# One layer of graph attention and a mixture of experts: the second normalisation split behind tile 7, the choice of experts in two parts, four places for turned rows

## The chip, the cores and the metric

The kernel runs on one core of a Trainium2 chip. The metric is the device time of one execution in microseconds, as the median of several runs. Before the change it is 1055.54 us (3 runs, 1054.88 to 1056.02).

The core has a matrix engine (TensorE, PE in the profile, with its weight loads as PEld), a vector engine (VectorE, DVE), an activation engine (ScalarE, ACT), GpSimd (POOL), and SyncE (SP), which here only issues transfers. Each engine runs its own list of instructions in order, and waits on semaphores for the others. Sixteen DMA engines carry out the transfers that SP and POOL issue.

## The reference, cut to what matters

There are N = 1354 rows of 256 numbers. Eight heads of attention come first, then eight experts of which each row takes two.

```python
x = x + gnn(layernorm(x), adj, adj, Wq, Wk, Wv, Wout)     # 8 heads, masked softmax over 1354 columns
y = layernorm(x)                                          # the "second normalisation"
gate_logits = y @ Wg + bg                                 # 8 numbers for each row
gate_top_k, gate_idx = top_k(gate_logits, 2)              # the choice of experts
gate_scores = softmax(gate_top_k)
h = gelu(einsum('td,edf->etf', y, W1) + b1[:, None, :])   # 256 -> 1024
expert_out = einsum('etf,efd->etd', h, W2) + b2[:, None, :]
moe_out = sum of the two chosen rows of expert_out, each by its score
return x + (moe_out + y)
```

All products of matrices are made from fp16 parts: each fp32 operand is split into a high and a low half, and three matmuls (high by high, high by low, low by high) stand for one.

## The kernel before, in words

The rows lie in T = 11 tiles of 128 (tile 10 has 74). The kernel has three stretches.

**Attention** (to about 850 us). For each head h: projections, then for t = 0 to 10 the scores of tile t (`scores`, PE), logits and row maximum (`row_logits`, DVE L843), exponential and the high half (`probs`, `probs_hi`, ACT L650, L663, L664), the low half (`probs_lo`, DVE L856, L861), two DMA transposes of the probabilities (`turn`, SP L414 for the high half, L418 for the low half), and three tiles later (LAG = 3) the product with the values (`attend`, PE L1285 on high halves, L1290 on low halves). `attend(h, t)` waits for the transposes of tile t and for `acc_done` of tile t - 2. The DVE adds its result to `acc` in `gather_rows` (L887, L890, L895).

**From attention to the experts** (850 to 889 us). In the last head the DVE takes row statistics as tiles come in (`stats2`, L762). After tile 9 it closes the variances of tiles 0 to 9 in one go (`row_vars`, L768, L770), ACT takes the square roots (L704), the DVE the reciprocals (`row_scales`, L775). `expert_inputs(t)` normalises tile t (L779) and makes the low half of tile t - 1 (L914, into `ynsp`); ACT makes the high halves (L625 by way of L716 to L722). Tile 10 has its own second round of variance, square root (L719) and reciprocal. PE then turns each tile (four 128x128 transposes, L1368), ACT copies the turned tile out of PSUM into `ynT` (L625 again), and PE makes 6 small matmuls for the gate logits, into one PSUM bank for all tiles (`glog_ps`, bank 3). All of this stands on PE behind `attend` of tile 10. When the last tile's logits are there (`gate_done`), the DVE scales them (L1025), takes for each tile the eight largest (`V.max`, L1029, 11 of them), the gap (L1031, from which ACT makes the scores), for each tile their indices (`V.max_index`, L1033, 11 pairs of instructions), and a copy to fp16 (L1035). A long chain of small steps on DVE and PE then gives each row its place in 29 blocks of 128 rows (BLOCKS), sorted by expert, each expert padded to whole blocks. It ends at `token` (L1085), from which POOL issues the first four gathers (`gather`, L593) of rows from `yn_rows`.

**Experts** (889 us to the end). Block j takes 128 rows of one expert. Block 0 and 1 are turned by PE (`block_T`, L1401) and copied by the DVE (`x_parts`, L1121); every later block is turned by a DMA transpose of SP (`x_turn`, L487 and L488). `block_H(j)` makes 48 matmuls into the hidden layer, ACT applies gelu (L741), the DVE splits the result (`h_parts`, L1135, L1137), `block_O(j)` makes 24 matmuls back, the DVE adds bias and score (`y_rows`, L1144, L1147). PE's order is H(1), O(0), H(2), O(1), and so on, ending in H(28), O(27), O(28). POOL scatters each block's rows with addition into the output (L616) and gathers the rows of block j + 4 (ring of XR = 4) ahead of that. A scatter waits for the landing of the one before (`mixed`).

What sets the order around the change is written out by hand:

- `xT`, the turned rows, has two places. `x_turn(j)` waits for the gathered rows (`x_in`) and for `ex_h >= 2 * (j - 1)`, which is the end of `block_H(j - 2)`.
- SP is one queue. After the two stores of `yn_rows` (L474) it loads `b2`, waits for experts 0 to 2, loads experts 3 and 4 (L451, 2 MB each), waits for ACT's last `base_ready` (L733), stores the base rows to the output (L483), then: wait for expert 3, load 5, wait for expert 4, `x_turn(2)`, load 6, `x_turn(3)`, load 7, wait for 5, `x_turn(4)`, wait for 6, `x_turn(5)`, wait for 7, and all later `x_turn`. A "wait" here is what raises `experts_ready` (L457), without which `block_H(j)` of that expert doesn't start.
- POOL's `gather(j + 4)` waits for `x_turned` of block j, and its first gather for `gate_done`.

## Time and profile before

| | us |
|---|---|
| median of 3 runs | 1055.54 |
| the profiled execution | 1056.72 |
| its span, first to last instruction | 1054.9 |
| PE busy (x9526) | 1004.4 (95%) |
| DVE busy | 690.9 (65%) |
| ACT busy | 464.0 (44%) |
| POOL busy | 325.4 (31%) |
| mean granted clock of TensorE | 0.982 |

The span is cut by the page into 40 slices of 26 us; PE is at nine tenths or more in all but the first, the 33rd and 34th (5 and 6 tenths) and the last (5). The granted clock is full in all slices except the two at about 850 to 900 us (7 and 6 tenths) and the last. A share of 95% thus holds two different things: stretches where PE is the limit, and one of some 40 us where it is not. A row of the trace reads: start, duration, engine, line, operation, what it writes and reads, and in brackets how long the engine was idle before it and on whom it waited.

### The profile page before, as it was taken

How to read it: one execution, taken by the hardware profiler on the slowest of the kernel's cores; microseconds unless marked ns; L12 is line 12 of the kernel's file. 1: busy time of each engine (PE TensorE's matmuls, PEld its weight loads, DVE VectorE, ACT ScalarE, POOL GpSimd, SP SyncE). 2: the span in 40 equal slices, each digit the busy share in tenths (PEclk: the TensorE clock that was granted, in tenths of full speed). 3: DMA queues.
4: the chain of work that ended last, by engine and by line, in shares of the span. 5: the costliest groups of instructions: out<-in, count | busy, mean ns of one | idle time of the engine just before them, and what ended most of it. 6: DMA issues, size and time to landing. Idle time of an engine off the chain costs nothing.

```text
span 1054.9 us, 24170 instructions
## 1 busy us (share of the span) xinstructions
PE 1004.4 (95%) x9526; PEld 805.6 (76%) x9526; DVE 690.9 (65%) x1345; ACT 464.0 (44%) x784; POOL 325.4 (31%) x226
## 2 busy tenths in 40 slices
PE   5999999999999999999999999999999956999995
PEld 5767886798679766977797679767967735999995
DVE  6799746664686467556745875587457675666663
ACT  5554434453444345434434444444344561444432
POOL 0000055205520643064315322532240002455542
PEclk9999999999999999999999999999999976999998
DMA  9666637863887288637844774488467699644462
GB/s 344 251 113 102 108 129 146 144 139 103 157 152 141 89 159 162 121 106 155 163 107 111 158 157 105 131 156 145 103 167 111 112 356 348 137 82 74 74 74 31
DMA packets 308885, 151.00 MB, mean 143 GB/s; under 512 B 276776, under 2 KB 297662, under 8 KB 307624
## 3 DMA queue, kind: packets, MB, share of 16 engines
q1 hardware_dynamic: 298600, 125.07, 53.9%
q0 software_dynamic: 10176, 24.39, 9.1%
q8 instruction: 79, 1.29, 0.5%
q14 instruction: 30, 0.25, 0.1%
HBM read 56.96 MB, written 23.61 MB: 76 GB/s over the span
## 4 chain that ended last, share of the span: by engine, by line
PE 70%; DMA 15%; DVE 8%; issue 4%; ACT 2%; POOLq 0%; POOL 0%; SPq 0%; DVEq 0%; ACTq 0%
PE ps L1200 45%; PE ps L1285 14%; DMA out_dram<-arena 12%; PE ps L1290 7%; PE ps L1302 2%; DMA out_dram<-acc 1%; DVE arena L906 1%; DVE arena L843 1%; DVE arena L861 1%; PE ps L1309 1%; DMA arena<-arena 1%; DVE arena L833 1%; DVE arena L904 1%; DVE arena L924 1%; ACT arena L625 1%
## 5 line engine op out<-in xcount | busy, mean ns | idle before, releaser
L1200 PE MATMUL ps<-arena 128*128 128x169 f16 (+7 forms) x6570 | 707.4, 268 | 11.5 <-DVE rowmax L843 2.6
L1200 PEld LDWEIGHTS ps<-arena 128*128 128x128 f16 (+1 forms) x6570 | 527.4, 98 | 177.0 <-issue 5.0
L650 ACT ACTIVATE arena<-arena,shift 128x1354 f32<-128x1354 f32 x88 | 125.5, 1426 | 216.5 <-DVE arena L861 172.1
L543 POOL TENSOR_TENSOR arena<-arena,wscale 128x1024 f32<-128x1024 f32 x32 | 64.8, 2025 | 388.9 <-DMA arena<-in_L_ffn_W_dram 304.4
L1285 PE MATMUL ps<-arena 128*128 128x256 f16 x1554 | 181.7, 273 | 1.6 <-DMA arena<-arena 1.6
L843 DVE CUSTOM_DVE_ANT_0 arena<-ps,arena 128x1354 f32<-128x1354 f32 x88 | 137.7, 1565 | 67.8 <-ACT arena L650 40.8
L625 ACT ACTIVATE arena<-ps 128x676 f16<-128x676 f32 (+4 forms) x132 | 99.5, 759 | 173.0 <-PE ps L1200 131.9
L1285 PEld LDWEIGHTS ps<-arena 128*128 128x128 f16 x1554 | 151.8, 98 | 23.2 <-DVE acc L895 1.8
L924 DVE SCALAR_TENSOR_TENSOR arena<-ps,arena 128x678 f16<-128x678 f32 (+3 forms) x120 | 106.7, 897 | 92.6 <-ACT arena L625 92.6
L663 ACT ACTIVATE arena<-arena 128x1354 f16<-128x1354 f32 x74 | 98.5, 1332 | 49.4 <-DMA arena<-arena 48.5
L861 DVE TENSOR_TENSOR arena<-arena 128x1354 f16<-128x1354 f32 x74 | 115.6, 1562 | 0.0
L741 ACT ACTIVATE arena<-ps,b1T 128x128 f32<-128x128 f32 x232 | 63.9, 379 | 106.7 <-DVE arena L1137 83.4
L1290 PE MATMUL ps<-arena 128*128 128x256 f16 (+1 forms) x814 | 101.1, 273 | 0.0
L1290 PEld LDWEIGHTS ps<-arena 128*128 128x128 f16 (+1 forms) x814 | 79.6, 98 | 9.2
L616 POOL DMA_INDIRECT out_dram<-arena x29 | 51.4, 1773 | 82.6 <-DVE arena L1147 41.1
L547 POOL TENSOR_TENSOR arena<-arena 128x1024 f16<-128x1024 f32 x32 | 73.5, 2296 | 2.5
L545 POOL TENSOR_TENSOR arena<-arena,zero 128x1024 f16<-128x1024 f32 x32 | 66.1, 2065 | 2.5
L856 DVE COPY arena<-arena 128x20 f16<-128x20 f16 x88 | 23.3, 264 | 49.5 <-DMA arena<-arena 30.1
L1144 DVE SCALAR_TENSOR_TENSOR arena<-ps,arena 128x256 f32<-128x256 f32 x29 | 12.3, 424 | 49.1 <-PE ps L1200 45.0
L1137 DVE SCALAR_TENSOR_TENSOR arena<-arena 128x512 f16<-128x512 f32 x58 | 40.1, 692 | 2.0
L895 DVE SCALAR_TENSOR_TENSOR acc<-ps,norm,acc 128x256 f32<-128x256 f32 x74 | 35.8, 484 | 5.3 <-PE ps L1290 2.8
L593 POOL DMA_INDIRECT arena<-yn_rows_dram,arena x29 | 30.3, 1046 | 14.1 <-issue 8.2
(158 smaller groups left out, 504.9 us busy)
## 6 DMA issues: line engine op xcount, KB each, us to landing
arena<-in_L_ffn_W_dram SPq DMA_DIRECT2D x32, 512.0 KB, 4.6
w_split_dram<-arena POOLq DMA_DIRECT2D x32, 512.0 KB, 5.0
arena<-w_split_dram SPq DMA_DIRECT2D x8, 2048.0 KB, 11.9
arena<-in_adj_dram SPq DMA_DIRECT2D x1, 4062.0 KB, 17.2
arena<-arena SPq DMA_TRANSPOSE x217, 3.7
arena<-in_L_gnn_Wk_dram SPq DMA_DIRECT2D x4, 512.0 KB, 6.6
arena<-in_L_gnn_Wq_dram SPq DMA_DIRECT2D x4, 512.0 KB, 9.6
arena<-in_L_gnn_Wv_dram SPq DMA_DIRECT2D x4, 512.0 KB, 12.7
```

Source lines behind the costliest of these rows:

```text
L543: gp.tensor_tensor(src, src, wscale[:].to_broadcast([P, 1024]), ALU.mult).then_inc(s["piece_scaled"], 1)
L545: gp.tensor_tensor(split_out[:, 0, :], src, zero[:].to_broadcast([P, 1024]), ALU.add).then_inc(s["piece_hi"], 1)
L547: gp.tensor_tensor(split_out[:, 1, :], src, split_out[:, 0, :], ALU.subtract).then_inc(s["stage_free"], 1)
L625: return A.activation(dst, src, ACT.Copy, scale=scale)
L650: A.activation(prob[:, 0:N], logits, ACT.Exp, bias=shift[:], scale=1.0 / HALF, accum_out=col(sums, t)).then_inc(s["exp_done"], 1)
L663: A.activation(prow[:, 0, 0:N], prob[:, 0:N], act_to, scale=scale)
L843: V.tensor_tensor_reduce(logits, flat[:, 512 * S_BANK[t % 2]:512 * S_BANK[t % 2] + N], bias[:, t, :], HALF / S_LOGIT, -3.0e38, ALU.add, AL ...
L861: V.tensor_tensor(prow[:, 1, 0:N], prob[:, 0:N], prow[:, 0, 0:N], ALU.subtract).then_inc(s["p_lo"], 1)
L924: V.scalar_tensor_tensor(lo, src, scale, hi, ALU.mult, ALU.subtract).then_inc(s["proj_lo"], 1)
L1200: last = M.matmul(dst, lhs(a), rhs(b), start=start and n == 0, stop=stop and n == 2)
L1285: last = M.matmul(out_ps, probT[:, i % 2, 0, c * P:(c + 1) * P], vo[:, b, c, :], start=c == 0 and b == 0, stop=False)
L1290: last = M.matmul(out_ps, probT[0:k, i % 2, 1, c * P:(c + 1) * P], vo[0:k, part, c, :], start=False, stop=c == T - 1)
```

## The change

- Row statistics of the last head are closed in two groups, tiles 0 to 7 (`EARLY = T - LAG = 8`) and tiles 8 to 10, where it was 0 to 9 and 10. The first group is closed before `gather_rows` of tile 8; `expert_inputs(0)` and `(1)` come before `gather_rows` of tile 9, `(2)` to `(5)` before that of tile 10.
- PE turns tiles 0, 1 and 2 before `attend` of tile 10; the gate logits of 0 and 1 come right behind it.
- The gate logits go to two PSUM banks: tiles 0 to 5 in bank 3, 6 to 10 in bank 0. `gate_done` is raised twice. The DVE chooses in two parts (`select`): tiles 0 to 5 (scaling, `max`, `max_index`), then 6 to 10 (scaling, `max`, gap, `max_index`). A few semaphores are joined to keep their number.
- `xT` has four places (two more in the part of `ynT` behind the rings `xb` and `yb`). `x_turn(j)` waits for `ex_h` only from j = 4 on, and there for the end of `block_H(j - 4)`.
- SP waits for experts 5, 6 and 7 in one place, behind the load of 7 and ahead of `x_turn(4)`.

```diff
+XT = 4
+EARLY = T - LAG
...
+        xT_more = f_x[:, (XR + YR) * 2 * D:(XR + YR + 2) * 2 * D].rearrange("p (r s f n) -> p r s f n", r=2, s=2, f=DT)
+        def x_slot(j):
+            return (xT if j % XT < 2 else xT_more)[:, j % 2, :, :, :]
...
-        glog_ps = ps[:, 3, 0:T * E].rearrange("p (t e) -> p t e", e=E)
+        glog_ps = [ps[:, b, 0:T * E].rearrange("p (t e) -> p t e", e=E) for b in (3, 0)]
...
             def x_turn(j):
                 sp.wait_ge(x_in[j % XR], 16 * (j // XR + 1))
-                sp.wait_ge(s["ex_h"], 2 * (j - 1))
-                sp.dma_start_transpose(xT[:, j % 2, :, :, :]...).then_inc(x_turned[j % 2], 16)
+                if j >= XT:
+                    sp.wait_ge(s["ex_h"], 2 * (j - XT + 1))
+                sp.dma_start_transpose(x_slot(j)...).then_inc(x_turned[j % XT], 16)
...
             expert_in(7)
-            experts_in((5,))
-            x_turn(4)
-            experts_in((6,))
-            x_turn(5)
-            experts_in((7,))
-            for j in range(6, BLOCKS):
+            experts_in((5, 6, 7))
+            for j in range(4, BLOCKS):
                 x_turn(j)
...
-            pool.wait_ge(s["gate_done"], 1)
+            pool.wait_ge(s["gate_done"], 2)
...
-                    A.activation(std[:, 0:T - 1], std[:, 0:T - 1], ACT.Sqrt).then_inc(s["std2_done"], 1)
+                    A.activation(std[:, 0:EARLY], std[:, 0:EARLY], ACT.Sqrt).then_inc(s["std2_done"], 1)
...
-                if t == 5:
+                if t == 6:
                     act.wait_ge(s["var2_done"], 2)
-                    A.activation(std[:, T - 1:T], std[:, T - 1:T], ACT.Sqrt).then_inc(s["std2_done"], 1)
+                    A.activation(std[:, EARLY:T], std[:, EARLY:T], ACT.Sqrt).then_inc(s["std2_done"], 1)
...
                 if last:
+                    row_vars("2", 0, EARLY, EPS * S_ACC * S_ACC)
                     gather_rows(h, T - 3)
                     stats2(T - 3)
                     probs_lo(h, T - 1)
+                    row_scales("2", 0, EARLY, 1)
+                    for t in range(2):
+                        expert_inputs(t)
                     gather_rows(h, T - 2)
                     stats2(T - 2)
-                    row_vars("2", 0, T - 1, EPS * S_ACC * S_ACC)
-                    row_scales("2", 0, T - 1, 1)
-                    for t in range(5):
+                    for t in range(2, 6):
                         expert_inputs(t)
                     gather_rows(h, T - 1)
                     dve.wait_ge(s["acc_done"], T * H + 1)
                     row_stats("2", T - 1)
-                    row_vars("2", T - 1, T, EPS * S_ACC * S_ACC)
-                    for t in range(5, T - 1):
+                    row_vars("2", EARLY, T, EPS * S_ACC * S_ACC)
+                    for t in range(6, EARLY):
                         expert_inputs(t)
-                    row_scales("2", T - 1, T, 2)
-                    for t in range(T - 1, T + 1):
+                    row_scales("2", EARLY, T, 2)
+                    for t in range(EARLY, T + 1):
                         expert_inputs(t)
...
+            def select(a, b, n):
+                dve.wait_ge(s["gate_done"], n)
+                V.scalar_tensor_tensor(glog[:, a:b, :], glog_ps[n - 1][:, a:b, :], ...).then_inc(s["glog_ready"], 1)
+                dve.wait_ge(s["glog_ready"], n)
+                for t in range(a, b):
+                    V.max(top8[:, t, :], glog[:, t, :]).then_inc(s["top8_ready"], 1)
+                dve.wait_ge(s["top8_ready"], b)
+                if b == T:
+                    V.tensor_tensor(gap, top8[:, :, 1], top8[:, :, 0], ALU.subtract).then_inc(s["gap_ready"], 1)
+                for t in range(a, b):
+                    V.max_index(idx8[:, t, :], top8[:, t, :], glog[:, t, :]).then_inc(s["idx_ready"], 1)
+            select(0, EARLY - 2, 1)
+            select(EARLY - 2, T, 2)
...
-            for t in range(T - LAG, T):
-                attend(H - 1, t)
+            def gate_turn(t):
+                pe.wait_ge(s["ynsp_lo"], t + 1)
+                if t >= 4:
+                    pe.wait_ge(s["ynT_ready"], t - 3)
+                for q in range(2 * DT):
+                    last = M.transpose(ynT_ps[t % 4][:, q * P:(q + 1) * P], ynsp[:, t, q // DT, ...], ident16[:])
+                last.then_inc(s["ynT_done"], 1)
+            def gate_logits(t):
+                pe.wait_ge(s["ynT_ready"], t + 1)
+                for ft in range(DT):
+                    last = three(glog_ps[0 if t < EARLY - 2 else 1][:, t, :], ...)
+                return last
+            attend(H - 1, T - 3)
+            attend(H - 1, T - 2)
             pe.wait_ge(s["wg_lo"], 1)
+            for t in range(3):
+                gate_turn(t)
+            attend(H - 1, T - 1)
+            gate_logits(0)
+            gate_logits(1)
+            for t in range(3, T):
+                gate_turn(t)
+                last = gate_logits(t - 1)
+                if t - 1 == EARLY - 3:
+                    last.then_inc(s["gate_done"], 1)
+            gate_logits(T - 1).then_inc(s["gate_done"], 1)
```

The waits of POOL and PE on `x_turned` are counted for four places instead of two (`turns_of(j)`), and `block_H` reads `x_slot(j)`.

## Rows read from the trace of the kernel before

**Rows 1.** Busy time by stretch: us of PE, PEld, DVE, ACT, POOL, clock, DMA share, GB/s.

```profile
875.00:889.30 14.30, 6.78 (x100) 6.41 (x100) 7.18 (x26) 2.29 (x8) 5.19 (x5) 0.59 0.89 331
889.35:1043.70 154.35, 152.71 (x2040) 142.14 (x2040) 99.88 (x199) 61.66 (x224) 73.76 (x52) 1.00 0.52 95
845.50:847.06 1.56, 0.01 (x2) 0.03 (x2) 1.38 (x9) 0.00 (x0) 0.00 (x0) 1.00 0.93 188
851.00:856.10 5.10, 2.50 (x43) 1.57 (x40) 4.08 (x15) 4.05 (x11) 0.00 (x0) 0.99 0.98 419
856.50:861.10 4.60, 4.03 (x56) 2.65 (x54) 2.51 (x9) 4.32 (x10) 0.00 (x0) 0.50 0.97 321
882.50:887.40 4.90, 4.88 (x52) 4.89 (x53) 1.41 (x4) 1.14 (x4) 0.56 (x1) 0.57 0.88 360
```

**Rows 2.** Chain that ended last, 838 to 852 us: start, us, what.

```profile
842.62 4.30 DMA arena<-arena
...
847.06 2.45 PE ps L1285 x21
849.51 1.20 PE ps L1290 x11
```

**Rows 3.** Instructions in order of time, last tiles of attention to the gate.

```profile
842.61 1.28 ACT L704 ACT_TABLE_LOAD   x1
...
843.04 1.56 DVE L861 TENSOR_TENSOR arena<-arena 128x1354 f16<-128x1354 f32 x1
...
847.86 0.22 DVE L775 RECIPROCAL rstd<-std 128x10 f32<-128x10 f32 x1 [0.28 <-ACT std L704]
...
849.00 0.43 DVE L914 SCALAR_TENSOR_TENSOR arena<-arena 128x256 f16<-128x256 f32 x1 [0.16 <-ACT arena L625]
...
852.70 0.48 DVE L895 SCALAR_TENSOR_TENSOR acc<-ps,norm,acc 128x256 f32<-128x256 f32 x1
...
860.13 0.60 ACT L625 ACTIVATE arena<-ps 128x512 f16<-128x512 f16 x1 [0.20 <-PE ps L1368]
...
861.14 0.25 DVE L1025 SCALAR_TENSOR_TENSOR arena<-ps,arena 128x88 f32<-128x88 f32 x1 [1.75 <-PE ps L1200]
```

**Rows 4.** The same view, from the choice of experts to block 0.

```profile
862.31 0.18 DVE L1031 TENSOR_TENSOR arena<-arena 128x11 f32<-128x11 f32 x1
...
862.47 0.16 DVE L1033 FIND_INDEX8 arena<-arena 128x8 uint32<-128x8 f32 x1
...
864.04 0.21 DVE L1035 CAST arena<-arena 128x88 f16<-128x88 uint32 x1
...
875.41 1.12 POOL L593 DMA_INDIRECT arena<-yn_rows_dram,arena  x1 [4.30 <-DVE arena L1085]
...
877.15 1.57 SPq L451 DMA_DIRECT2D arena<-w_split_dram  x1
...
881.24 0.61 PE L1401 MATMUL ps<-ident,arena 128*128 128x128 f16 x4 [6.57 <-DMA arena<-yn_rows_dram,arena]
```

**Rows 5.** Transfers issued at 876 to 878, 892 to 894, 898 to 900: median to landing.

```profile
arena<-yn_rows_dram,arena POOLq DMA_INDIRECT x2, 5.4
...
arena<-w_split_dram SPq DMA_DIRECT2D x1, 2048.0 KB, 10.2
...
arena<-arena SPq DMA_TRANSPOSE x1, 7.9
```

**Rows 6.** All 27 transposes of L488: time to landing.

```profile
DMA to landing us min/median/max: 2.4/3.3/7.9
```

**Rows 7.** Chain that ended last: the first and the 28th landing of a scatter.

```profile
896.14 8.44 DMA out_dram<-arena
...
1043.42 3.84 DMA out_dram<-arena
```

**Rows 8.** Instructions in order of time: the last two `y_rows` of the DVE.

```profile
1041.46 0.42 DVE L1144 SCALAR_TENSOR_TENSOR arena<-ps,arena 128x256 f32<-128x256 f32 x1
...
1043.90 0.42 DVE L1144 SCALAR_TENSOR_TENSOR arena<-ps,arena 128x256 f32<-128x256 f32 x1 [1.64 <-PE ps L1200]
```

54 lines of the change are left out of this document (18 added, 36 removed).

## The prediction

> **What bounds the kernel now.** I read the busy time by stretch first. From 889.35 to 1043.70 us PE is busy 152.71 of 154.35 us at the full clock (granted 1.00, the level of 2.4 GHz), while DVE, ACT and POOL have room [rows 1]. An edit there gains only if it takes work or a wait from PE, and 1.6 us is all the idle time there is. In the two stretches ahead of it PE isn't the limit: from 875.00 to 889.30 it is busy 6.78 of 14.30 us, and the clock is near its lower level of 1.2 GHz [rows 1]. So second I read the chain of waits and the order of time from 842 us on: which wait ends last at each step. The reader is to see there one thread. The transpose of tile 10's high half is issued at 842.62 and lands 4.30 us later; `attend` of tile 10 runs from 847.06 to 850.71 [rows 2]; the DVE comes to that tile's `gather_rows` only at 852.70, two us late, as it has been at `expert_inputs` of the first tiles [rows 3]; the last copy into `ynT` starts at 860.13 and the choice of experts at 861.14 [rows 3]; it ends at 864.04; the first gather is issued at 875.41, and PE, idle 6.57 us, starts block 0 with it at 881.24 [rows 4]. What comes out of this thread before 881.24 comes out of the end, unless something later holds it. Third, the end of the chain: it runs over the scatters, each waiting for the one before, 28 landings from 896.14 on [rows 7].
>
> **1. Choice of experts in two parts.** Before, from L1025 at 861.14 to the copy L1035 at 864.04: 2.90 us [rows 3, 4]. Of it scaling with its start is 0.29, 11 `max` take (862.31 - 861.43) = 0.08 each, the gap 0.10 until the first index, and 11 `max_index` 0.146 each (load and find, 0.16 being the find alone [rows 4], overlapped). The second part handles 5 tiles: 0.29 + 5 x 0.08 + 0.10 + 5 x 0.146 + 0.04 = 1.56. The path gets 2.90 - 1.56 = 1.34 shorter. The first part (6 tiles: 0.29 + 0.48 + 0.03 + 0.88 = 1.7 us) is extra on the DVE. It hides in the 1.75 us that the DVE sits idle ahead of L1025 [rows 3], just; without that cover it costs up to 0.35 (a second start of each step). Its logits (tiles 0 to 5) are made long before. The second bank costs nothing: the same matmuls.
>
> **2. Where PE waits now.** The eight-tile variances (0.8 us) run while the DVE waits for `attend` of tile 8, nothing there. ACT's table load for the root runs at 842.61 to 843.89 as before [rows 3], and the root now at 844.1. `probs_lo` of tile 10 ends at 843.04 + 1.56 = 844.60 [rows 3], so the reciprocal is at 844.5 instead of 847.86: 3.34 us sooner. From reciprocal to the start of the low half of tile 0 was 849.00 - 847.86 = 1.14, its end 1.57 [rows 3]: now 846.1, PE turns tile 0. But `expert_inputs(t)` makes the low half of tile t - 1, so tile 1's comes only in `expert_inputs(2)`, behind `gather_rows` and `stats2` of tile 9 (1.3 us), at 848.05, and tile 2's, one step of 0.65 on, at 848.7. PE now has the turning of tiles 1 and 2 ahead of `attend` of tile 10 and is an in-order engine: `attend`, whose transpose lands at 846.92 [rows 2], starts at about 849.1, 2.0 us later than now. This is a wait that the change adds. Behind it on PE stand all gate logits. At 3.65 us (2.45 + 1.20 [rows 2]) it ends at 852.75, and the DVE, done with its six tiles by 850.5, takes it at 852.8, against 852.70. So at the full clock the added wait costs 0.1: it eats just the slack that the DVE's lateness had left.
>
> What follows is paced by ACT, 0.79 us a tile (a high half and a copy). Before, five high halves were left when tile 10's variance was known, now five as well, but the sixth one is ready a step sooner, and one root stands between them (0.2). I get the last copy at 859.45 instead of 860.13, and the second `gate_done` at 860.4. The DVE's first part ends at 860.6 though, so that decides: the second starts 861.14 - 860.6 = 0.5 sooner. Sum with part 1: 1.34 + 0.5 = 1.8 less, if the clock holds.
>
> **3. The clock.** PE's dense work now pauses from 845.5 to 849.1, with only three tiles' transposes (0.3 us each) inside. The trace bounds what that does. In the idle gap of 845.50 to 847.06 the granted clock stayed 1.00 [rows 1]. From 851.00 to 856.10, with PE busy 2.50 of 5.10 us, it held nearly to the end (0.99) and was 0.50 behind it [rows 1]. The new pause is 3.6 us with about 1 us of work: between the two in length, emptier than the second. I take it that the clock falls around the start of `attend` more often than not. The price: 48 matmuls of block 0 take 4.8 us at the lower level (0.57 mean granted) and 2.6 at the full one [rows 1, 4]; for `attend`'s 3.65 us the whole price is 3.65, and since dense work brought the level back in 4.5 us there, I take a third of it, 1.3 us (both ends: 0 and 3.65). By then `gate_done` is at 861.7, the DVE's part is no longer the limit, and part 1 and 2 together leave 1.34 - 0.55 = 0.8 less at the copy L1035.
>
> The Trainium skill (TensorE: Matmul & The Clock Gate, section What's actually happening) calls the throttled state the default one, which activity releases. By that rule the pause with little in it would drop the clock and the term is 0.8; by the row of the idle gap alone it would be 1.8.
>
> **4. From there to block 0.** The chain L1035 to L1085 is untouched, so the first gather goes at 875.41 - 0.8 = 874.6. It lands under a load of other transfers: gathers issued in this stretch took 5.4 us [rows 5]. The load of expert 5, issued at 877.15 [rows 4], hangs on ACT's base rows, which move by 0.3 at most; the gather gains distance from it. I take 0.5 sooner beyond the shift; the ends are 0 and 1.4 (there the DVE's copies for block 0 take over).
>
> **5. SP's order and four places.** `x_turn(2)` waited for block 0's hidden layer (887.4), and loads 6 and 7 stood behind it. Now they go at about 884 and 886 instead of 888.7 and 893.6. No `block_H` waits for an expert today, so this gives nothing by itself. Its price could be contention: a transpose issued beside load 7 took 7.9 us to land, against 3.3 in the median [rows 5, 6]. `x_turn(2)` and `(3)` have 8 us and more in hand. `x_turn(4)` is the tight one: it now waits for all three loads. One load alone takes 10.2 us [rows 5]; three in a row, issued by 886, I put at 897 to 901, plus 3.3 for the transpose [rows 6]: 900.3 to 904.3, against about 904.2 at which block 4 wants it. Value taken 0; ends 0 and 3.
>
> **6. Later transposes.** They no longer wait for `block_H(j - 2)` but only for their rows, which land at about the time when the scatter before is issued. PE waits for none of them now and so gains nothing. They move by 1 to 2 us relative to the scatters. The scatters' 28 landings go from 8.44 to 3.84 [rows 7] and average 4.57, with 0.75 from one landing to the next issue: 28 x 5.32 = 149.0 us, while from 896.14 to the last one at 1048.0 there are 151.9. The chain of scatters has 2.9 us of slack over the stage. At the end, `y_rows` of blocks 27 and 28 are at 1041.46 and 1043.90 [rows 8], closer than a scatter's 4.6: the last scatter can't be before (1041.46 + 0.8 + 0.75) + 4.6 = 1047.6, and is at 1048.0. So this gives 0.3 at most; I take 0.3.
>
> **Sum.** 0.8 + 0.5 + 0 + 0.3 = 1.6 us. The profiled execution took 1056.72 (span 1054.9 and 1.8 around it): 1055.1 after. The median of the runs is 1.18 below the profiled one, so **1053.9 us**.
>
> **The rivals.**
>
> *The clock holds and the gather gains in full.* For it: the gap of rows 1 that left the clock alone. Against: this pause is more than twice as long. 1.8 + 1.4 + 0.3 = 3.5 us: 1052.0.
>
> *Block 4 waits.* The three loads crowd each other, and `x_turn(4)` lands late. For it: landings of 7.9 in this very place [rows 5]. Against: all three are issued 4 to 8 us sooner. With load 7 landing where it does now (893.6 + 10.2 = 903.8) the transpose lands at 907.1 and block 4 starts 2.9 late, less on the way what was won (1.6): 1.3 over the run of before, 1056.8; with half of that wait 1055.4, which I take.
>
> *The scatters become the bound: slower than before.* Transposes moved onto the scatters' start stretch their landings. Place: L616, all blocks. The slack is 2.9 us, and 1.3 of shift at the start adds to it nothing, as the end moves along: from a mean landing of 4.57 + 2.9 / 28 = 4.67 on, the scatters end last. At 4.87 it is 28 x 0.3 - 2.9 = 5.5 later than PE allows, less 1.3: 1059.7. For it: the mean of 4.57 already stands 0.7 over a landing with no transpose beside it, 3.84 [rows 7]. Against: that 0.7 is paid today, and the transposes are as many and as large as before.
>
> **How the numbers follow.** 0.2% is 2.1 us, about what a measurement can tell: faster is below 1053.4, slower above 1057.7. My case 0.45, with its own range 1052.9 to 1054.9 (0.10 of it faster). The clock holds: 0.27, of which 0.26 is faster. Block 4: 0.16, of which 0.02 slower. The scatters: 0.12, 0.10 slower. Faster 0.36, same 0.52, slower 0.12. The range 1051.2 to 1056.7 takes in the first three and leaves the scatters and the ends beyond.
>
> **What would show it.** `attend` of tile 10 starts near 849.1, behind a PE wait on the DVE's L914; granted clock below 1.00 in 849 to 854; the copy L1035 at 863.2 (862.2 if the clock holds); the first turning of block 0 at 880; no PE wait on L488 in front of block 4; scatters landing in 4.7 or less; PE's last stretch still 154 us. I am wrong if `attend` isn't late, if a gap opens near 904, or if the last scatter is more than 5 us behind PE's end.

## The result, and the profile after

The changed kernel takes 1059.71 us (median of 6 runs, 1059.09 to 1060.47) against 1055.78 for the kernel before, timed beside it: 3.9 us slower, ratio 1.0037, 95% interval 1.0028 to 1.0047. The forecast was 1053.9, with 1051.2 to 1056.7 as its range: wrong in sign. Timed again later (e5 below), the same kernel gave 1060.29 against 1056.69, ratio 1.0025 [1.0013, 1.0037].

The profiled execution took 1060.47 (span 1058.6) against 1056.72 (1054.9) before. Not all of these 3.7 us lie in what was changed. The last row of logits of tile 10 on the DVE, which stands ahead of what the change moves, starts at 836.75 instead of 835.05; over the twenty profiled executions of this study it lies anywhere from 834.63 to 837.42. So I count from it, and write "+12.0" for 12.0 us behind it. From there to the end it is 219.85 us before and 221.85 after: 2.0 us. Of the 3.9 us between the medians the trace therefore places 2.0 behind that point; the rest lies ahead of it or between executions.

PE in the order of time, around the last `attend` (start, us, what, idle ahead of it in brackets); it answers to [rows 2]:

```profile
845.84 1.37 PE L1308 MATMUL ps<-arena 128*128 128x256 f16 x11
847.92 0.38 PE L1381 MATMUL ps<-ident,arena 128*128 128x128 f16 x4 [0.71 <-DVE arena L924]
849.78 0.40 PE L1381 MATMUL ps<-ident,arena 128*128 128x128 f16 x4 [1.48 <-DVE arena L924]
850.44 0.40 PE L1381 MATMUL ps<-ident,arena 128*128 128x128 f16 x4 [0.26 <-DVE arena L924]
850.67 4.12 PE L1303 MATMUL ps<-arena 128*128 128x256 f16 x21
854.63 1.37 PE L1308 MATMUL ps<-arena 128*128 128x256 f16 x11
```

Three tiles are turned in a pause of PE, each behind its low half L924 of the DVE, and only then comes `attend`, at +13.9 against +12.0. Its 21 matmuls take 4.12 us, where they took 2.45 [rows 2]. The stretches, with the columns of [rows 1]:

```profile
847.05:850.60 3.55, 1.10 (x13) 0.63 (x12) 3.29 (x11) 1.76 (x6) 0.00 (x0) 1.00 1.13 234
850.60:856.10 5.50, 5.50 (x47) 4.33 (x46) 1.52 (x6) 1.61 (x5) 0.00 (x0) 0.69 0.94 386
892.99:1047.29 154.30, 150.13 (x2004) 139.48 (x2002) 101.74 (x195) 63.59 (x224) 68.89 (x52) 1.00 0.47 94
```

The clock is at its full level (1.00, 2.4 GHz) in the pause and falls behind it, in `attend`: a mean of 0.69, as it is at the lower level (0.50, 1.2 GHz) for a part of these 5.5 us. The last line shows where the time went: of 154.3 us with the experts PE is now idle for 4.2, against 1.6 in [rows 1]. The choice of experts on the DVE, against [rows 3, 4]:

```profile
863.90 0.20 DVE L1039 SCALAR_TENSOR_TENSOR arena<-ps,arena 128x40 f32<-128x40 f32 x1
...
865.52 0.21 DVE L1053 CAST arena<-arena 128x88 f16<-128x88 uint32 x1
```

From the second part to the copy it is 1.62 us instead of 2.90. Then SP's queue (L464 the loads of experts, L502 the transposes of rows, L496 the store of the base rows) and PE in the same time:

```profile
872.05 8.00 SPq L496 DMA_DIRECT2D out_dram<-acc  x2
880.17 1.27 SPq L464 DMA_DIRECT2D arena<-w_split_dram  x1
885.76 1.22 SPq L502 DMA_TRANSPOSE arena<-arena  x1
887.03 0.58 SPq L464 DMA_DIRECT2D arena<-w_split_dram  x1
887.93 2.58 SPq L502 DMA_TRANSPOSE arena<-arena  x1
890.55 0.58 SPq L464 DMA_DIRECT2D arena<-w_split_dram  x1
907.69 2.51 SPq L502 DMA_TRANSPOSE arena<-arena  x2
...
SPq L470 <- DMA arena<-w_split_dram: 16.5, 4, 7.1
...
PE ps L1218 <- issue: 3.6, 4, 1.8
...
904.48 4.08 PE L1218 MATMUL ps<-arena 128*128 128x128 f16 x46 [0.87 <-issue]
910.32 1.90 PE L1218 MATMUL ps<-arena 128*128 128x128 f16 x31 [1.75 <-issue]
...
arena<-w_split_dram SPq DMA_DIRECT2D x1, 2048.0 KB, 17.0
arena<-arena SPq DMA_TRANSPOSE x1
...
arena<-arena SPq DMA_TRANSPOSE x1, 2.4
```

(`SPq L470 <-` is what the queue waited for, `PE ps L1218 <-` what PE did from 880 to 925: us, times, longest.) Load 7 is issued at 890.55, three us sooner than before, but takes 17.0 us to land (10.2 in [rows 5]): 907.5. The joint wait for experts 5, 6 and 7 (L470) ends with it, and 0.2 later `x_turn(4)` is issued. It lands in 2.4 us, and PE, idle for 1.75, goes on with block 4 at 910.32 (905.67 before; counted from the last row of logits 2.95 later). Another 0.87 goes inside block 3's hidden layer, where PE waited for nothing that the trace shows. From `y_rows` of block 0 to that of block 5 it is 30.31 us, against 27.25 before. The account from the last row of logits on: the choice and the way to block 0's output +0.1, blocks 0 to 5 +3.1, blocks 5 to 28 -0.3, from there to the last scatter -0.9: 2.0.

### The profile page after: what moved, and what is told of

It reads as the page before. It is cut to its first block, busy times and chain, and to the rows that moved or that the text cites. A ratio compares the mean times of both kernels' runs of the same rounds, so it can differ in the third digit from the quotient of the medians.

```text
span 1058.6 us, 24169 instructions
## 1 busy us (share of the span) xinstructions
PE 1006.5 (95%) x9526; PEld 806.8 (76%) x9526; DVE 701.2 (66%) x1346; ACT 465.6 (44%) x784; POOL 318.7 (30%) x226
## 4 chain that ended last, share of the span: by engine, by line
PE 85%; DVE 10%; issue 2%; DMA 2%; ACT 1%; POOLq 0%; POOL 0%; DVEq 0%; ACTq 0%
PE ps L1218 59%; PE ps L1303 14%; PE ps L1308 7%; PE ps L1320 2%; DVE arena L871 2%; DVE arena L853 1%; DVE arena L916 1%; PE ps L1327 1%; DVE arena L843 1%; DVE arena L914 1%; DVE arena L934 1%; ACT arena L635 1%; DMA arena<-yn_rows_dram,arena 1%; DMA arena<-arena 0%; ACT arena L673 0%
## 5 line engine op out<-in xcount | busy, mean ns | idle before, releaser
L1218 PE MATMUL ps<-arena 128*128 128x169 f16 (+7 forms) x6570 | 708.5, 269 | 14.5 <-issue 4.8
L1218 PEld LDWEIGHTS ps<-arena 128*128 128x128 f16 (+1 forms) x6570 | 528.2, 98 | 179.7 <-issue 8.4
L626 POOL DMA_INDIRECT out_dram<-arena x29 | 46.1, 1591 | 89.4 <-DVE arena L1165 75.5
L603 POOL DMA_INDIRECT arena<-yn_rows_dram,arena x29 | 30.7, 1059 | 14.5 <-issue 8.2
```

The lines of the kernel that those rows point to most:

```text
L1218: last = M.matmul(dst, lhs(a), rhs(b), start=start and n == 0, stop=stop and n == 2)
```

## The experiments

Each pair of times is the median of the kernel and that of the kernel before, timed on the same chip beside it; the ratio behind it, with its 95% interval, is an estimate from all runs of both, and can part from the quotient of the two medians by up to 0.0010. A ratio of 0.0010 is 1.06 us. Each kernel has 7 to 12 runs, before has 19 to 35. The runs are called e1 to e18.

**Which half is it?** First (e1) the choice in two parts, with the second normalisation behind tile 7, but two places and SP's old order:

```diff
-XT = 4
+XT = 2
-            experts_in((5, 6, 7))
-            for j in range(4, BLOCKS): x_turn(j)
+            experts_in((5,)); x_turn(4); experts_in((6,)); x_turn(5); experts_in((7,))
+            for j in range(6, BLOCKS): x_turn(j)
```

> Normalisation split, turned tiles ahead of attend and the choice in two parts, as changed; SP's order and the two places of xT as before. Theory A (the 3.9 us come from block 4's rows, turned late behind the loads): this is 0 to 1 us off the kernel before (1055.3 to 1056.8), no PE gap in front of blocks 3 and 4, copy of the indices at -0.2 to +0.2 against before, counted from the last scores. Rival B (the pause ahead of attend of tile 10 and its low clock carry the loss): 2.5 to 4 us slower than before.

Measured 1057.29 against 1056.56, 1.0005 [0.9995, 1.0014]. In its trace the copy of the indices is at +27.1, 1.9 sooner than before and not within 0.2 of it: the pause of PE is there, but the clock didn't fall. PE in the order of time, and the stretch of the pause and that of `attend`:

```profile
849.45 2.46 PE L1307 MATMUL ps<-arena 128*128 128x256 f16 x21
...
846.00:849.50 3.50, 1.06 (x13) 0.75 (x14) 3.27 (x11) 1.71 (x6) 0.00 (x0) 1.00 1.23 263
849.50:855.00 5.50, 4.82 (x67) 4.18 (x63) 3.08 (x13) 2.29 (x6) 0.00 (x0) 1.00 0.99 422
```

The other half alone (e2), `XT = 4` and the new order on the kernel before:

> Four places of xT and SP's new order (loads 6 and 7 early, one wait for experts 5 to 7 ahead of the transpose of block 4); normalisation and choice of experts as before. Theory A: 2.5 to 4 us slower than before (1058.3 to 1059.8), the PE gap of about 1.8 us in front of block 4 is there, load 7 lands 14 us or more behind its issue. Rival B: within 1 us of before.

Measured 1056.72, 1.0000 [0.9991, 1.0009], so not theory A's 2.5 to 4 us, though its trace has waits of 0.53 inside block 3's hidden layer and of 0.88 ahead of block 4. Then (e4) the choice in two parts alone, without moving the normalisation:

```diff
 (kernel before)
+            select(0, EARLY - 2, 1)
+            select(EARLY - 2, T, 2)
```

> The kernel before with the choice of experts in two parts and two PSUM banks alone. By step 1 of the prediction the copy of the indices comes 1.34 us sooner behind the last gate logits; Theory A, with nothing between that takes it back: 1.0 to 1.5 us faster than before (1054.1 to 1054.8). Rival: the first gather's landing is set by the other transfers and takes the gain: within 0.3 us of before.

Measured 1055.57, 0.9990 [0.9980, 1.0001]. And (e3) the changed kernel with experts 5, 6 and 7 waited for one by one between the transposes, the other lines as they are:

```diff
-            experts_in((5, 6, 7))
+            experts_in((5,)); x_turn(4); experts_in((6,)); x_turn(5); experts_in((7,))
```

> The changed kernel with one edit: SP's waits for experts 5, 6, 7 stand singly between the transposes as before (5, turn 4, 6, turn 5, 7). Theory A1 (the joint wait holds the transpose of block 4): the gap ahead of block 4 goes, 1.5 to 3 us faster than the changed kernel (1056.7 to 1058.2). Rival A2 (the loads themselves, issued close together, crowd the transposes and the rows, whatever waits): transposes of blocks 3 and 4 still land late, less than 1 us won.

Measured 1059.35, 1.0021 [1.0009, 1.0033]; PE idle 1.66 inside block 0's output layer and 1.11 inside block 3's hidden layer, again with no releaser. The wait ahead of block 4 is gone, as theory A1 had it, but not the time: these waits stand in its place. Neither half costs what both cost together, and the joint wait alone isn't the cause. In the trace of the choice alone (e4) the copy comes 1.3 sooner (+27.7), block 2's output still 0.8 sooner, and block 3's 0.6 later than in before: PE waits for 1.59 us ahead of block 4. What is won ahead of block 0 is held up there.

**The order on SP's queue.** The changed kernel once more (e5):

> The changed kernel as it is, beside the other variants on one chip. Both theories: 2 to 4 us slower than before; PE gaps of together 2 us or more in blocks 3 and 4 in the profile.

Measured 1060.29, 1.0025; of the 12 runs two lie at 1056, three near 1058.7 and seven from 1060.1 to 1061.1. With (e6) the transposes of blocks 2, 3 and 4 ahead of load 6, and the waits for experts spread:

```diff
-            x_turn(2); expert_in(6); x_turn(3); expert_in(7); experts_in((5, 6, 7)); ...
+            x_turn(2); x_turn(3); x_turn(4); expert_in(6); experts_in((5,)); x_turn(5)
+            expert_in(7); experts_in((6,)); x_turn(6); experts_in((7,)); ...
```

> The changed kernel; SP issues the transposes of blocks 2, 3 and 4 ahead of the loads of experts 6 and 7, and waits for 5, 6, 7 singly. Theory C (transposes stand in SP's own queue behind whatever 2 MB load was issued before them, and land with it): these three land within 5 us of issue, PE's gaps ahead of blocks 2 to 4 go, 2 to 3.5 us faster than the changed kernel. Rival D (the DMA engines as a whole are full in this stretch, whichever queue and order): the first gathers and transposes stay late, under 1 us won.

Measured 1060.45, 1.0036 [1.0022, 1.0049], where theory C had 2 to 3.5 us less than the changed kernel. No wait through block 4, but waits of 0.62, 1.32 and 0.92 ahead of blocks 5 to 7. They only moved. The trace names no releaser for them, but SP's queue itself stands waiting for the gathers (up to 9.3 us for one), and the second scatter, issued at 903.74 beside load 7, takes 10.4 us, which is rival D's side of it. And (e7) with loads 3 to 7 spread over blocks 3 to 10:

```diff
+            x_turn(2); x_turn(3); expert_in(3); x_turn(4); expert_in(4); x_turn(5); x_turn(6)
+            experts_in((3,)); expert_in(5); ... expert_in(6) behind x_turn(8), expert_in(7) behind x_turn(10)
```

> The changed kernel; the loads of experts 3 to 7 are moved behind the transposes of blocks 3, 4, 6, 8 and 10, so that the stretch from the gate to block 2 has none of them beside it. Theory C and D both: the first gather lands in 3.5 us instead of 6 (2.5 us sooner), no PE gap ahead of blocks 1 to 4; 4.5 to 6.5 us faster than the changed kernel, 1 to 3 faster than before. If the gather still takes 6 us, the other transfers (stores, base rows) set it.

Measured 1064.35, 1.0073 [1.0048, 1.0099]. With no load beside it the first gather lands in 3.4 us (5.8 in before, from its issue to the first turning on PE; the row below is that of the run with late loads):

```profile
arena<-yn_rows_dram,arena POOLq DMA_INDIRECT x1, 3.4
```

Block 5's output comes 1.6 sooner than before, but each of the three later loads has a scatter beside it that lands in 6.4, 10.6 and 7.8 us, the gather behind it is late, and PE waits for up to 3.34 us (before 947.9): blocks 8 to 16 take 50.6 us instead of 43.3. The 4.5 to 6.5 us expected against the changed kernel didn't come: it is 4.1 slower than that. Loads have to be somewhere, and this is a worse place.

**The clock.** The run of the prelude alone (e1), but (e8) PE turns only tile 0 ahead of the last `attend`, and ACT makes three more high halves ahead of its copies of the turned tiles:

```diff
-            for t in range(3):
-                gate_turn(t)
-            attend(H - 1, T - 1)
+            gate_turn(0)
+            attend(H - 1, T - 1)
+            gate_turn(1)
+            gate_turn(2)
```

> The first experiment's kernel (SP and xT as before) with PE turning only tile 0 ahead of attend of tile 10, and ACT making the high halves of tiles 3 to 5 ahead of the copies of turned tiles 1 and 2. Theory E (the low halves of tiles 1 and 2 hold attend back by 1.9 us, and the pause drops the clock in it): attend starts at 12.0 us behind the last logits as before and takes 3.7, tile 10's rows are gathered 1.8 us sooner than before, the indices are copied 2.5 to 3.1 us sooner. In the run's time 1 to 2.5 us faster than before, as block 4 gives part of it back. Rival (ACT is the pace in any order): indices sooner by 1.4 only, as with the choice in two parts alone.

Measured 1055.55, 0.9992 [0.9982, 1.0003]. PE in the order of time:

```profile
847.75 0.38 PE L1399 MATMUL ps<-ident,arena 128*128 128x128 f16 x4 [0.71 <-DVE arena L942]
848.43 2.45 PE L1321 MATMUL ps<-arena 128*128 128x256 f16 x21 [0.30 <-DMA arena<-arena]
850.72 1.36 PE L1326 MATMUL ps<-arena 128*128 128x256 f16 x11
```

`attend` starts at +11.8 behind its own transpose, and its first 21 matmuls take 2.45 again; the copy is at +25.7 instead of +29.0.

Eight more profiled executions have the pause of the changed kernel, e1, e3, e5, e6, e7, e9, e13 and e18. In five of them, and in the changed kernel's, the clock fell in or just ahead of `attend`, and the copy is at +28.3 to +28.8. In three, e1, e6 and e18, it stayed at 1.00, and the copy is at +27.1. PE, ACT and the DVE run the same code up to here in all nine, so what parts them lies in the execution and not in the edits, and the fall costs the copy 1.2 to 1.7 us. The other 1.4 to 1.7 between +27.1 and the +25.4 to +25.7 of all runs with attend first are the wait and ACT's order. The three executions that kept the clock are the fastest, the fastest and the second fastest of their kernels' runs; that the clock sorts the other runs too is likely, but no trace shows them.

The same on top of the changed kernel (e11), with its order and its four places:

> The changed kernel with its SP order and its four places, and with e8's order on PE and ACT, so that attend of tile 10 starts near 11.8 behind the last row of logits and doesn't run at the lower clock. Theory A: the choice ends 3 us sooner but the joint wait for experts 5, 6 and 7 still holds the transpose of block 4: y0 to y5 30 or more, median 1057 to 1059. Theory C (what costs is the fall of the clock, which also puts base store and load 5 late against the gathers): store and load come sooner, y0 to y5 near 28, median 1054.5 to 1055.5.

Measured 1057.79, 1.0012 [1.0003, 1.0022]: 1.4 us better than the changed kernel (1.0025 in e5), and it still waits for 1.74 ahead of block 4.

**Transposes of blocks 2 and 3 held.** The changed kernel (e9), but those two wait for the hidden layers of blocks 0 and 1 again (and so do loads 6 and 7 behind them), and the waits for experts are single:

```diff
-                if j >= XT:
-                    sp.wait_ge(s["ex_h"], 2 * (j - XT + 1))
+                sp.wait_ge(s["ex_h"], 2 * (j - XT + 1) if j >= XT else 2 * (j - 1))
```

> The changed kernel, but the transposes of blocks 2 and 3 wait for the hidden layers of blocks 0 and 1 again, as before the change, and loads 6 and 7 behind them; experts 5, 6 and 7 are waited for singly. Four places are left from block 4 on. Theory A (the loss is made by the early loads and transposes crowding each other and the base store between 880 and 908 us): no late transposes, y0 to y5 near 28 instead of 30.3, and a median 1.5 to 4 below the changed kernel: 1056 to 1058. Theory B (the loss comes from four places as such, transposes beside scatters in all later blocks): as the changed kernel, 1059.5 to 1060.5, and y0 to y5 still near 30.

Measured 1057.40, 1.0011 [0.9999, 1.0022]: the median is theory A's, but from `y_rows` of block 0 to that of block 5 (y0 to y5) it is still 30.2, with a wait of 2.57 ahead of block 4. With attend first as well (e10):

> The same (two transposes held, four places from block 4 on), and PE turns only tile 0 ahead of the last attend, with ACT's high halves ahead of the turned copies as in the run e8. Theory A: e8's gain of 1.1 plus the 0.9 that four places gave at the end: 1054.5 to 1055.2, last scatter within 3.4 of the second last row of outputs. Theory B: four places cost as much as in the changed kernel: 1058 or more.

Measured 1056.57, 1.0002 [0.9994, 1.0011], above the 1054.5 to 1055.2 of theory A. The queue and PE of this run (SP's issues; PE's wait; landings of load 7 and of the transpose behind it):

```profile
890.18 0.58 SPq L464 DMA_DIRECT2D arena<-w_split_dram  x1
890.94 18.91 SPq L501 DMA_TRANSPOSE arena<-arena  x3
...
905.46 10.77 PE L1235 MATMUL ps<-arena 128*128 128x128 f16 x129 [2.53 <-issue]
...
arena<-w_split_dram SPq DMA_DIRECT2D x1, 2048.0 KB, 12.2
...
arena<-arena SPq DMA_TRANSPOSE x1, 14.3
```

PE's wait of 2.53 was followed by a fall of the clock (0.50 from 906.9 to 910.3), so that y0 to y5 takes 31.8; in e9 the clock stayed at 1.00 behind a wait of 2.57.

The transpose of block 4 is issued 0.76 behind load 7, at 890.94, seven us sooner than in before (897.58), and is no use: it takes 14.3 us and lands at 905.2, behind the load (902.4), as in before (905.5). A transpose issued behind a load of 2 MB in SP's queue lands behind the load. The Trainium skill (DMA: Bandwidth & Descriptors, section Queues, rings and completion order) says that each SDMA engine consumes the descriptors of one ring in order. These landings agree with that, and so do the packets. Packets, MB and share of the 16 engines in e10, of SP's queue q1 and POOL's q0, first from 897 to 901, then of q1 from 902 to 904:

```profile
q1 hardware_dynamic: 96, 1.57, 92.7%
q0 software_dynamic: 35, 0.04, 5.5%
...
q1 hardware_dynamic: 529, 0.13, 32.4%
```

The load's packets are of 16 KB (1.57 MB in 96), the transposes' of 256 B (0.13 MB in 529). The last of load 7 begins at 901.3, the 512 of the transpose run from 902.0 to 904.4: the transpose begins when the load in front of it is through (in the kernel before and in e17 its first packets begin 1.0 and 1.8 us ahead of the load's last one). The first scatter goes by POOL's own queue, and its packets lie among those of the load from 899.1 on, up to 902.3; it takes 10.0 us even so, and the gather behind it in that queue starts only then. So the order within SP's queue holds the transpose, while scatter and gather are late beside the load in a queue of their own. No run gave the transpose a queue of its own, so how much it would gain by one stays open.

**The transpose of block 4 ahead of load 7.** On the run just shown (e12):

```diff
-            x_turn(3); expert_in(7); experts_in((5,)); x_turn(4); experts_in((6,)); x_turn(5)
+            x_turn(3); experts_in((5,)); x_turn(4); expert_in(7); x_turn(5); experts_in((6,))
+            x_turn(6); x_turn(7); experts_in((7,)); ...
```

> As the run with attend first and two transposes held, and the transpose of block 4 is issued ahead of load 7, that of block 5 right behind it. Theory A: the transpose of block 4 lands in 3 to 5 instead of 8, no PE wait over 0.3 ahead of block 4, and y0 to y5 at 26.8 to 27.5: median 0.5 to 1.2 below that run, 1053.5 to 1054.5. The rival (the load's bytes cost the same wherever they stand): block 4 is in time, but block 5 or 6 waits as long, and the median is that run's.

Measured 1054.24, 0.9986 [0.9971, 1.0001]. Issues of the transposes of blocks 3 and 4 and of load 7, PE's wait, landing of load 7:

```profile
890.39 2.71 SPq L501 DMA_TRANSPOSE arena<-arena  x2
893.15 0.57 SPq L464 DMA_DIRECT2D arena<-w_split_dram  x1
...
910.03 6.18 PE L1237 MATMUL ps<-arena 128*128 128x128 f16 x80 [1.21 <-DMA arena<-arena]
...
arena<-w_split_dram SPq DMA_DIRECT2D x1, 2048.0 KB, 10.3
```

No wait ahead of block 4, though its transpose takes 6.4 us (3 to 5 were expected), since load 6 is still in front of it until 895.9. But PE waits 1.21 ahead of block 5: the gather issued at 896.19 takes 9.49 beside load 7, and its transpose can go only at 905.70. That the wait moved to block 5 is the rival's; that 1.6 us (0.0016) came of it all the same is the theory's. The same order alone in the changed kernel (e13):

> The changed kernel, all of it, and one thing more in SP's program: the transpose of block 4 is issued ahead of load 7 (behind the wait for expert 5), that of block 5 right behind load 7, and experts 6 and 7 are waited for between later transposes. Theory A (the loss is the transpose of block 4 held by load 7 and the joint wait): the PE wait of 1.75 ahead of block 4 goes, y0 to y5 27 to 27.8, median 2.3 to 3.5 below the changed kernel: 1056.5 to 1057.8. Theory D (the loss is spread over the stage): 1059 or more.

Measured 1058.63, 1.0011 [0.9995, 1.0026]: y0 to y5 27.2 as theory A had it, but a median above its 1056.5 to 1057.8. The 12 runs spread from 1054.4 to 1060.5, so that the 1.5 us that this edit brings by the ratios (from 1.0025) aren't clear of the noise. And alone in the kernel before (e14):

> The kernel before with that one order alone (transpose of block 4 ahead of load 7, which with two places goes when block 2's hidden layer is made, near 898). Theory A says that load 7 delays this transpose in the kernel before too (7.9 to land), but that it is just in time there: the transpose lands in 3 to 5, the median gains 0 to 0.6. If block 4 isn't what holds: no change, and load 7 issued at 899 instead of 893.6 costs nothing, as its expert is first needed at block 22.

Measured 1056.38, 1.0000 [0.9987, 1.0013]: block 4 was just in time there. With two places, on the run with attend first (e15, which is e8 with this order):

> The run e8 (choice in two parts, attend first, two places for turned rows) with the transpose of block 4 ahead of load 7. Theory A: its waits of 0.87 ahead of block 4 go, median 0.7 to 1.2 below e8: 1054.3 to 1054.9 in e8's terms, that is the ratio to before 0.998 to 0.9985. Against the same with four places (0.9986) it tells what four places give: 0.5 to 0.9 less at the end with them, or nothing.

Measured **1053.59** against 1056.39, 0.9969 [0.9957, 0.9980], 2.8 us faster than before, and with the narrowest spread of all experiments (1052.5 to 1054.6). Issues; landing of the transpose of block 4 and of load 7:

```profile
891.50 6.52 SPq L502 DMA_TRANSPOSE arena<-arena  x2
898.07 0.57 SPq L464 DMA_DIRECT2D arena<-w_split_dram  x1
...
arena<-arena SPq DMA_TRANSPOSE x1, 3.0
...
arena<-w_split_dram SPq DMA_DIRECT2D x1, 2048.0 KB, 9.6
```

The transpose lands in 3.0 us, load 7 goes five us later, its gather (897.30) is ahead of it, and the only wait left up to block 5 is 0.29. The run e12 without the hold on blocks 2 and 3 (e16):

> The run with the fourth transpose ahead of load 7, but the transposes of blocks 2 and 3 and load 6 between them go without waiting for the hidden layers. Theory A (only what stands behind load 7 matters): as that run, 1054 to 1055. Rival (loads 6 and 7 sooner crowd gathers, first scatter and transposes): 1056 to 1057.5, first scatter landing 9 or more, block 2 or 3 late by 0.5 or more.

Measured 1056.22, 1.0002 [0.9991, 1.0012], with waits of 1.01 inside block 0's output layer and 1.11 inside block 3's hidden layer. The hold, which the change took out as an idle wait, is worth 1.7 us here (0.9986 against 1.0002), with an uncertainty as large.

**What the hold protects.** These waits inside a block end with no semaphore ("issue"), so no transpose can be their cause: PE had the rows. The queue that brings instructions shows one packet of 0.02 MB shortly ahead of each. Below, from the changed kernel timed again: the packet of the stretch 894.5 to 895.0, and PE behind it.

```profile
q8 instruction: 1, 0.02, 13.8%
...
890.55 4.92 PE L1218 MATMUL ps<-arena 128*128 128x128 f16 x67 [0.61 <-DVE arena L1144]
897.13 1.06 PE L1218 MATMUL ps<-arena 128*128 x7 [1.66 <-issue]
```

In the kernel before, the packet that answers to it came at 886.5 to 887.0, ahead of block 1's hidden layer (889.35), when load 6 wasn't issued yet. In us from the start of that layer, packets by the half us in which they begin:

| kernel | turns 2, 3 held | first packet | wait behind it | second packet | wait behind it |
|---|---|---|---|---|---|
| before, e1, e4, e8, e9, e10, e12, e14, e15, e17, e18 | yes | -2.9 to 0.0 | 0 | +6.7 to +8.5 | 0 (e9: 0.2) |
| e13 | no | +1.5 | 0 | +9.0 | 0 |
| e2 | no | +0.6 | 0 | +10.1 | 0.53 |
| e11 | no | +2.1 | 0 | +10.6 | 0.84 |
| after | no | +1.8 | 0 | +10.8 | 0.87 |
| e16 | no | +3.5 | 1.01 | +12.0 | 1.11 |
| e5, e3 | no | +4.0 | 1.66 | +12.5 | 1.11 |

In all eleven kernels that hold the two transposes these packets are in time; in the seven traces with the early order behind load 6 they are late, and the later they come the longer PE stands still (waits with a named releaser left out). The two others have no such wait: e6, with blocks 2 to 4 turned ahead of load 6, has its packets at +1.3 and +6.3, and e7, with no hold but loads at 883.4 and 887.6, at +0.3 and +7.3, so a load close by doesn't delay them by itself. All nine waits end 1.2 to 1.5 us behind the end of the packet, and they stand at two places of PE's program only, ahead of the 168th and the 271st matmul counted from the first turning of block 0, whatever the time. So the early loads seem to cost in a second way: PE runs out of instructions, for up to 2.8 us in all. That the packet belongs to PE, and that the loads delay it, is read from this agreement; no run moved the packet alone.

**What parts e12 from e15: places or the time of load 7?** In e17, else as e12, `x_turn(4)` waits for block 2 as with two places:

```diff
-                sp.wait_ge(s["ex_h"], 2 * (j - XT + 1) if j >= XT else 2 * (j - 1))
+                sp.wait_ge(s["ex_h"], 2 * (j - XT + 1) if j > XT else 2 * (j - 1))
```

> The run e12 (four places, attend first, transposes of blocks 2 and 3 held, that of block 4 ahead of load 7), but the transpose of block 4 waits for block 2's hidden layer too, so that load 7 goes at 898 as with two places in e15, and four places are left from block 5 on. If the time of load 7 is what parts e12 (0.9986) from e15 (0.9969): as e15, 0.9965 to 0.9975, no gap above 0.3 ahead of blocks 3 and 4. If the four places themselves cost (transposes beside scatters in every later block): as e12, 0.9982 to 0.999, with y5 to y28 longer than e15's 121.1.

Measured 1053.65 against 1056.43, 0.9971 [0.9960, 0.9982]: as with two places, load 7 at 898.20. No wait above 0.3 stands ahead of blocks 3 and 4, as expected; there are 0.32 inside block 3's output layer, with no releaser, and 0.64 ahead of block 5, whose transpose, issued at 900.19, stands behind load 7 (landed at 909.3). In this pair (e17, e15) four places cost nothing and give nothing. Last, e15 without attend first (e18):

> The choice in two parts as in the changed kernel (last attend behind the turned tiles, at the lower clock) with two places and the transpose of block 4 ahead of load 7, so e15 without attend first. If the clock's cost passes to the end here as it did under the new order (e16 to e13: 1.0): ratio 0.998 to 0.9985, 1 above e15. If the gain ahead of block 0 was only lost at block 4 in the run of the choice alone with the prelude (1.0005), this order alone brings it under 0.9985.

Measured 1055.83, 0.9995 [0.9985, 1.0004]: 2.7 us above e15, more than expected. Its trace doesn't show them: it is one of those that kept the clock, and its execution took 1054.30, that of e15 1054.49. Three of its 12 runs lie at 1053.9 to 1054.4, with a mean granted clock of 0.984, and nine at 1054.7 to 1057.7, with 0.982. That fits a clock that falls in most executions; it is argued, not shown.

## Why the prediction was wrong

The ratios of kernels that differ in one edit, in units of 0.001 (about 1.06 us). By the intervals above each single difference has an uncertainty of 1.3 to 2.0, so it is the agreement over the pairs that counts. The second edit also sends load 7 later, and from e5 and e11 it breaks up the joint wait.

| edit | pairs | ratio falls by |
|---|---|---|
| attend first | e1 to e8, e5 to e11, e9 to e10, e13 to e16, e18 to e15 | 1.3, 1.3, 0.9, 0.9, 2.6 |
| transpose of block 4 ahead of load 7 | before to e14, e1 to e18, e5 to e13, e11 to e16, e10 to e12, e8 to e15 | 0, 1.0, 1.4, 1.0, 1.6, 2.3 |
| transposes 2 and 3, loads 6 and 7 held back | e3 to e9, e16 to e12 | 1.0, 1.6 |
| load 7 five us later still | e12 to e17 | 1.5 |
| two places instead of four | e17 to e15 | 0.2 |

**1, choice in two parts: right.** 1.62 us against 1.56 forecast; the other part was hidden. Alone it is worth up to 1 us (0.9990), with an interval that just includes no change.

**2, the added wait: right.** `attend` starts 1.9 later (2.0 forecast), behind L924 of the DVE.

**3, the clock: right in kind, too small.** `attend` takes 5.33 instead of 3.65: 1.7, against 1.3 (ends 0 and 3.65). With it the copy comes 0.2 sooner, not 0.8. "More often than not" fits six traces of nine, and where the clock held the copy came 1.9 sooner, as the 1.8 of the rival had it. I treated the 2.0 of wait as free but for 0.1 and the clock as a price to pay; against e1 at full clock (+27.1), attend first (+25.4 to +25.7) still brings the copy 1.4 to 1.7 sooner. The order that does without both was to be had, and by the ratios it is worth 1 to 2.7 us. The 2.6 us that I gave 48 matmuls at the full clock stands in none of the rows it names.

**4, the gather: missed.** 0.5 sooner was forecast; it is 5.99 from the first issue to PE's first turning, against 5.83. The base rows move with the clock's loss: the store goes at 872.05 and in before at 869.68, counted from the last row of logits 0.7 later, and load 5 goes 1.3 later; in e1, where the clock held, the store goes 1.0 sooner. I had them move by 0.3 at most, as though ACT's chain didn't hang on `attend`. But the distance from load 5, on which the 0.5 rested, did grow, from 1.7 to 3.3 us, and gave nothing: the store, and load 4, which lands at 881.6, still lie beside this gather. With step 3 this leaves block 0's output 0.1 later, where 1.3 sooner was forecast.

**5, SP's order: the step that failed.** It stood in the sum at 0, with ends 0 and 3, and block 4's wait as a rival at 0.16. Blocks 0 to 5 took 3.1 us more. Two terms of it were wrong, and one was missing. The loads were to go at 884 and 886: they went at 887.03 and 890.55. "Three in a row, issued by 886, I put at 897 to 901": the last landed at 907.5. I had one row of 10.2 for a load; issued closer together (the three within 10.4 us, before within 16.4), load 7 took 17.0, and load 6, which this trace doesn't time, took 14.5 in e5, against 8.2 in e1 and e4 with the old order (load 5 takes 13.6 before and 13.7 after). That `x_turn(2)` and `(3)` have 8 us in hand was right: in e5 `x_turn(2)` takes 9.4, and no trace of the early order has PE waiting ahead of block 2 or 3. The rival had the place, and the start of block 4 as 2.9 late, which is what it is (2.95); a part of this came with the wait of 0.87 inside block 3, and its time, 1056.8 in full, still lies 2.9 under the measured one; 1.6 of that is the gain it took for won. I gave it too little, since I counted "issued sooner" as "landed sooner". The trace of e10 shows that this doesn't follow. The missing term is, as it seems, the instructions of PE, late behind the early loads: 0.87 here, 2.8 in the second trace of the same kernel.

**6, the end: no gain from four places.** From the last `y_rows` to the issue of the last scatter it is 3.2 us instead of 4.1, more than the 0.3 forecast. But e1, e4, e8, e15 and e18, with two places, show 3.2 to 3.3 too, and e14 4.2. Before, the chain that ended last ran over the scatters [rows 7]; in the changed kernel PE is late, and that chain has time to catch up. The 0.9 hides a part of PE's delay; it isn't won.

The scatters as a bound: false. Over blocks 5 to 28 they are issued 5.37 us apart, against 5.32, and PE takes no longer there than before. The slack of 2.9 was sized too large: from a landing to the next issue it is 0.79 to 0.80 in most cases, 0.75 only in the last ones, which leaves 1.8. But the mean of the first 28 landings is 4.07 us, not over 4.67 but 0.5 under the 4.57 of before. From block 5 on the mean landing is 3.8 to 4.2 in the four-place kernels (e7, with its late loads, has 4.3) and 4.3 to 4.4 in the two-place ones: the transposes got out of the scatters' way, but no time came of it.

**What stays open.** The medians part by 3.9, the traces by 2.0 behind the last row of logits and by 1.7 ahead of it. Both profiled executions of the changed kernel start that row late (836.75 and 837.42), but the fourteen other kernels that carry its normalisation start it at 834.6 to 836.6, so I can't tell whether this belongs to the change. The parts don't add up either, 0.7 and 0.2 alone and 3.9 together, and one trace for each kernel can't say which of the waits is there how often: e1's is of its fastest execution and ends at +216.7, 3.2 below before (1.9 of it are there at the copy, as the clock held), while its median is 0.7 above. A reading that fits the table is that each of the three (the late base store and load 5 with the fall of the clock, the transpose behind load 7, the late instructions) has a little slack, which the others use up. It is argued, not shown.

## What to carry to other kernels

A transfer that is issued sooner is not landed sooner: behind a large load in the same queue it lands after the load. Before taking out a wait that "holds nobody up", ask what it keeps back; here it kept two loads of 2 MB away from the gathers, the first scatter and, as it seems, PE's own instructions, and the transpose that is needed next belongs ahead of the load that is needed eighteen blocks later. And when an in-order engine gets small work ahead of dense work, look at both prices, the wait and the clock that the dense work then starts with. One profiled execution can show a clock that most others don't have, so a small edit is judged by the medians and more than one trace.

## What the runs showed of the hardware

- A transpose of one block of rows in SP's queue landed in 3.0 us (e15, e18) with no load under way in front of it, and in 7.9 or 14.3 behind a load of 2 MB issued 4 or 0.8 us before it. Its 512 packets of 256 B began 0.7 us behind the last packet of the load (e10), while a scatter's packets, of POOL's queue, lay between those of the load.
- Loads 5 to 7, of 2 MB, took 8.1 (e14) to 17.1 us (e5) to land, load 7 the longest where all three were issued within 10 us, and lengthened the rest: the first gather from 3.4 to about 6, a gather beside load 7 to 9.5, the first scatter from 3.9 (e15) to 8.4 and 9.8.
- A pause of 3.6 us with 1.1 us of small matmuls in it was followed by a fall of the clock in six of nine profiled executions (in the changed kernel 0.69 on the mean over the next 5.5 us, and 1.7 us lost on 32 matmuls) and by none in three (1.00 over 5.5 us in e1). Two pauses of 0.7 and 0.3 around one tile's transposes left it at 1.00 through `attend` (e8). A wait of 2.53 us was followed by a fall in e10, one of 2.57 by none in e9.
- PE stood still for 0.5 to 1.7 us inside a block, with no semaphore to wait for, and went on 1.2 to 1.5 us behind the end of a packet of the instruction queue, nine times in six traces.
